# Last pair of rates computed between scans, and causal weights with two route matrices loaded one stage ahead

## The edit

State space: the series and the blend of the last rate group become seven single steps, one behind every fifth scan pair from the fifth on. The last gate block moves behind the first two scan inputs on TensorE; the last two gates and the last logarithm move behind the second decay pair on ScalarE. The last group's logarithm and series lie in the buffer of x, so the next x is loaded when the last rates are ready. The order of the three state buffers is turned, so that the first scan doesn't write over the gate weights.

Causal stage: its identity, mask, four weights and the first two latents are loaded in the linear stage, last in that stage's queue. The latent, the keys and the values come ahead of the turning of x. Routed stage: two of the eight route matrices are loaded in the causal stage, and the identity is that of the causal stage.

```diff
-        ln_sp = [more[:, 0:2, :], c_all[:, 8:10, :]]
-        ser_sp = [scaled_sb[:, 1, :, :, :].rearrange("p i t n -> p i (t n)"), more[:, 2:4, :]]
+        scaled_1 = scaled_sb[:, 1, :, :, :].rearrange("p i t n -> p i (t n)")
+        ln_sp = [more[:, 0:2, :], c_all[:, 8:10, :], more[:, 0:2, :], x_sb[:, 0:2, :]]
+        ser_sp = [scaled_1, more[:, 2:4, :], scaled_1, x_sb[:, 2:4, :]]
...
-        h, hc = h + [more[:, 0:2, :]], hc + [more[:, 2:4, :]]
+        h, hc = [more[:, 0:2, :]] + h, [more[:, 2:4, :]] + hc
...
-                gates(b, (6, 7))
+                gates(b, (6,))
                 start, end = NBLK * DUOS * b, NBLK * DUOS * (b + 1)
                 inputs(start)
                 inputs(start + 1)
+                gates(b, (7,))
...
-                    if g >= 2:
-                        act.wait_ge(dt_ready, NBLK // 2 * b + g - 1)
-                    act.activation(ln_sp[g % 2], e_sp[g], ACT.Ln, bias=1.0).then_inc(ln_done, 1)
+                    if g == 2:
+                        act.wait_ge(dt_ready, NBLK // 2 * b + 1)
+                    if g == 3:
+                        act.wait_ge(proj_full, at(b, "gate", NBLK - 1) + 1)
+                    act.activation(ln_sp[g], e_sp[g], ACT.Ln, bias=1.0).then_inc(ln_done, 1)
...
-                gated(b, 6)
-                gated(b, 7)
                 for g in range(start, end):
                     blk, j, n = parts(g)[1:]
-                    if g < start + 4:
+                    if g < start + RING:
                         act.wait_ge(dt_ready, NBLK // 2 * b + g - start + 1)
+                    if j == 0 and blk == 6:
+                        act.wait_ge(dt_ready, NBLK // 2 * (b + 1))
                     if g >= start + RING:
                         act.wait_ge(h_ready, 2 * (g - RING + 1))
                     for i in range(2):
                         c = blk * NSTATE + 2 * j + i
                         act.activation(decay[slot(g)][:, i, :], dt[:, blk, :], ACT.Exp, scale=a_sb[:, c:c + 1]).then_inc(decay_ready, 1)
                     if g == start + 1:
+                        gated(b, 6)
+                        gated(b, 7)
+                        logarithm(3)
...
+            def series(b, g, k):
+                e, ser = e_sp[g], ser_sp[g]
+                if k == 0:
+                    dve.wait_ge(exp_done, NBLK // 2 * b + g + 1)
+                    link(dve.tensor_scalar(ser, e, -1 / 4, 1 / 3, ALU.mult, ALU.add))
+                elif k == 1:
+                    link(dve.tensor_tensor(ser, ser, e, ALU.mult))
+                else:
+                    link(dve.scalar_tensor_tensor(out=ser, in0=ser, scalar=-1 / 2 if k == 2 else 1.0, in1=e,
+                                                  op0=ALU.add, op1=ALU.mult))
+
+            def softplus(b, g, k):
+                e, ln, pair = e_sp[g], ln_sp[g], dt[:, 2 * g:2 * g + 2, :]
+                if k == 0:
+                    dve.wait_ge(ln_done, NBLK // 2 * b + g + 1)
+                    link(dve.tensor_scalar(e, e, LOG1P_SMALL, None, ALU.is_lt))
+                elif k == 1:
+                    dve.memset(pause[:, :], 0.0)
+                    link(dve.copy_predicated(ln, e.bitcast(mybir.dt.int32), ser_sp[g]))
+                else:
+                    dve.scalar_tensor_tensor(out=pair, in0=pair, scalar=0.0, in1=ln,
+                                             op0=ALU.max, op1=ALU.add).then_inc(dt_ready, 1)
...
-                series(b, 0)
-                softplus(b, 0)
+                for k in range(4):
+                    series(b, 0, k)
+                for k in range(3):
+                    softplus(b, 0, k)
                 dve.wait_ge(dt_ready, NBLK // 2 * b + 1)
                 dt_u(NBLK * b)
-                series(b, 1)
-                series(b, 2)
-                softplus(b, 1)
-                softplus(b, 2)
-                series(b, 3)
+                for g in (1, 2):
+                    for k in range(4):
+                        series(b, g, k)
+                for g in (1, 2):
+                    for k in range(3):
+                        softplus(b, g, k)
                 start, end = NBLK * DUOS * b, NBLK * DUOS * (b + 1)
-                dve.wait_ge(proj_full, at(b, "gate", NBLK - 1) + 1)
+                late = 0
+                dve.wait_ge(dt_ready, NBLK // 2 * b + 3)
                 for g in range(start, end):
                     blk, j, n = parts(g)[1:]
-                    if g == start + 2:
-                        softplus(b, 3)
+                    if g == start + 1:
+                        dve.wait_ge(proj_full, at(b, "gate", NBLK - 1) + 1)
                     scan(g)
+                    if late < 7 and g - start == 4 + 5 * late:
+                        series(b, 3, late) if late < 4 else softplus(b, 3, late - 4)
+                        late += 1
                     if j == 2 and blk:
                         finish(n - 1)
                 finish(NBLK * b + NBLK - 1)
...
+            for name, src in kept_from:
+                sp.dma_start(kept[name], src).then_inc(kept_in, 16)
...
-        first = [("xT", i) for i in range(4)] + [("latT", i) for i in range(2)]
-        first += [(kind, i) for kind in ("k", "v", "q") for i in range(4)]
+        first = [("latT", i) for i in range(2)] + [(kind, i) for kind in ("k", "v", "xT", "q") for i in range(4)]
...
-            sp.dma_start(id_sb[:, :], ident).then_inc(id_in, 16)
             sp.dma_start(x_tok[:, 0:TB, :], x_in[0]).then_inc(x_loaded[0], 16)
-            sp.dma_start(lat[:, 0, :, :], ctx_rows[:, 0, 0:CAUSAL_KT, :]).then_inc(lat_loaded[0], 16)
-            for dst, src in ((wk_sb[:, :], wk), (wv_sb[:, :], wv), (wq_sb[:, :, :], wq), (mask_sb[:, :], mask), (wo_sb[:, :, :], wo)):
-                sp.dma_start(dst, src).then_inc(w_in, 16)
-            sp.dma_start(lat[:, 1, :, :], ctx_rows[:, 1, 0:CAUSAL_KT, :]).then_inc(lat_loaded[1], 16)
             sp.dma_start(x_tok[:, TB:2 * TB, :], x_in[1]).then_inc(x_loaded[1], 16)
+            for e in range(AHEAD):
+                sp.dma_start(route[:, e, :], w_route[:, e, :]).then_inc(route_in, 16)
...
-                    pe.wait_ge(w_in, 5 * 16)
...
-            sp.dma_start(route_sb[:, 0, :], w_route[:, 0, :]).then_inc(route_in[0], 16)
             sp.dma_start(b_route_sb[:, :], b_route.partition_broadcast(P)).then_inc(small_in, 16)
             sp.dma_start(lane_sb[:, :], lane).then_inc(small_in, 16)
-            for e in range(1, EXPERTS):
-                sp.dma_start(route_sb[:, e, :], w_route[:, e, :]).then_inc(route_in[e], 16)
+            for e in range(AHEAD, EXPERTS):
+                sp.dma_start(route_sb[e], w_route[:, e, :]).then_inc(route_in[e - AHEAD], 16)
```

More of the change, by code:

```diff
@@ L214, in _ @@
                 rows(c_all[:, 15:16, :], NSTATE + 15, 1, c_in[3])
-                sp.wait_ge(dt_ready, NBLK // 2 * (b + 1))
+                sp.wait_ge(dt_ready, NBLK // 2 * b + 2)
                 rows(c_all[:, 8:12, :], NSTATE + 8, 4, c_in[2])
                 if b + 1 < BATCH:
-                    sp.wait_ge(proj_full, at(b, "gate", NBLK - 1) + 1)
+                    sp.wait_ge(dt_ready, NBLK // 2 * (b + 1))
                     sp.dma_start(x_sb[:, :, :], xT[b + 1]).then_inc(x_in, 16)
@@ L409, in _ @@
                             biased(m)
-                for g in range(1, NBLK // 2):
+                for g in (1, 2):
                     logarithm(g)
@@ L485, in _ @@
                     if j == 0 and blk + 1 < NBLK:
-                        pool.wait_ge(dt_ready, NBLK // 2 * b + (1 if blk == 0 else NBLK // 2))
+                        pool.wait_ge(dt_ready, NBLK // 2 * b + (blk + 1) // 2 + 1)
                         if n >= 1:
@@ L1463, with linear_attention @@
 LIN_EPS = 1e-6
-def linear_attention(nc, x_in, wq, wk, wv, wo, bq, b_rows, decay_row, decay_col, same_head, ident, x_out):
+def linear_attention(nc, x_in, wq, wk, wv, wo, bq, b_rows, decay_row, decay_col, same_head, ident, x_out, kept, kept_from):
     with ExitStack() as ctx:
@@ L1518, in filled @@
             return ring[:, j % BANKS, :]
+        kept_in = s.sem("kept_in")
         block = ctx.enter_context(nc.Block())
@@ L1538, in _ @@
                 sp.dma_start(x_out[b], x_tok[:, TB * b:TB * b + TB, :]).then_inc(stored, 16)
+            sp.wait_ge(kept_in, 16 * len(kept_from))
             sp.wait_ge(stored, 16 * BATCH)
@@ L1732, with causal_attention @@
 CAUSAL_KT = SEQ // P
-def causal_attention(nc, x_in, ctx_rows, wq, wk, wv, wo, mask, ident, x_out):
+AHEAD = 2
+def causal_attention(nc, kept, x_in, ctx_rows, route, w_route, x_out):
     with ExitStack() as ctx:
@@ L1742, in causal_attention @@
         PT = 1664
-        wq_sb, wo_sb = s.sb("wq", [P, KD, D]), s.sb("wo", [P, KD, D])
-        wk_sb, wv_sb = s.sb("wk", [P, D]), s.sb("wv", [P, D])
-        id_sb, mask_sb = s.sb("id", [P, P]), s.sb("mask", [P, P])
+        wq_sb, wo_sb, wk_sb, wv_sb, id_sb, mask_sb, lat = (kept[n] for n in ("wq", "wo", "wk", "wv", "id", "mask", "lat"))
         x_tok = s.sb("x", [P, NT, D])
```

(44 more changed lines are left out.)

## The computation

```python
x = _layernorm(x + _L0_attn_ref(...))    # state space
x = _layernorm(x + _L0_xattn_ref(...))   # latent attention
x = _layernorm(x + _L0_ffn_ref(...))     # experts
x = _layernorm(x + _L1_attn_ref(...))    # linear attention
x = _layernorm(x + _L1_xattn_ref(...))   # causal attention on a latent
x = _layernorm(x + _L1_ffn_ref(...))     # routed heads

# state space: 1024 channels, 16 states
dt = softplus(ts @ dt_proj_w.T + dt_proj_b)          # the rates
dA, dBx = exp(dt[..., None] * A), (dt * uT)[..., None] * Bm[:, :, None, :]
h[t] = dA[t] * h[t - 1] + dBx[t]                     # the scan
y = einsum('bliN,blN->bli', h, Cm) + D * uT

# causal stage
qp, (k, v) = q @ Wq.T, split(latent_kv @ Wkv_expand.T, 2)
out = softmax(causal(qh @ kh.T / sqrt(32))) @ vh @ Wout.T

# routed heads
logits = x.reshape(b, 512 * 512) @ switch_w.T + switch_b   # 8 route matrices of 1 MB
gate, top_idx = top_k(softmax(logits), 2)
```

## Baseline

| | |
|---|---|
| median of three runs | 4560.58 us |
| profiled execution | 4560.94 us, span 4558.9 us |
| TensorE busy (PE) | 4204.2 us, 92% |
| VectorE busy (DVE) | 2365.3 us, 52% |
| ScalarE busy (ACT) | 1885.1 us, 41% |
| GpSimd busy (POOL) | 1414.8 us, 31% |
| mean granted TensorE clock | 0.961 |

### One profiled run, no edit

How to read it: one execution, slowest core, us unless ns; L and a number is a source line. 1 busy time by engine, 2 the same in 40 slices (tenths; PEclk the granted TensorE clock), 3 DMA queues, 4 the chain that set the end, 5 groups by cost and what they waited for, 6 DMA issues and landing times. The chain is left out here.

```text
span 4558.9 us, 43467 instructions
## 1 busy us (share of the span) xinstructions
PE 4204.2 (92%) x15383; PEld 2132.5 (47%) x15383; DVE 2365.3 (52%) x3342; ACT 1885.1 (41%) x4117; POOL 1414.8 (31%) x758
## 2 busy tenths in 40 slices
PE   8999999999979999999999999997799599799958
PEld 3654645645534444444444444443465244344423
DVE  6867858858634444544444445442200244467656
ACT  4956938939623333333333333332122110255522
POOL 1853826818622322232223222221133011000012
PEclk9999999999989999999999999998799799799979
DMA  2001001010031111111111111102633400100031
GB/s 112 12 29 55 1 37 47 1 65 10 10 123 43 37 41 34 34 57 34 34 34 54 33 34 34 43 29 76 209 67 67 171 10 19 68 22 10 10 137 42
DMA packets 57282, 226.51 MB, mean 50 GB/s; under 512 B 7984, under 2 KB 9776, under 8 KB 44784
## 3 DMA queue, kind: packets, MB, share of 16 engines
q1 hardware_dynamic: 46512, 201.78, 12.4%
q0 software_dynamic: 9120, 21.51, 2.5%
q10 hardware_dynamic: 1440, 0.45, 0.0%
HBM read 179.15 MB, written 44.56 MB: 49 GB/s over the span
## 5 line engine op out<-in xcount | busy, mean ns | idle before, releaser
L999 POOL TENSOR_TENSOR lat_prob<-lat_prob,lat_inv 128x1024 f32<-128x1024 f32 x256 | 479.2, 1893 | 1345.3 <-DVE lat_inv L1035 1345.3
L938 ACT ACTIVATE lat_prob<-lat_score,lat_nmax 128x1024 f32<-128x1024 f32 x256 | 285.2, 1114 | 448.3 <-DVE lat_nmax L1030 448.1
L484 POOL TENSOR_TENSOR ssm_w_in<-ssm_w_in,ssm_c_all 128x1024 f32<-128x1024 f32 x172 | 410.9, 2389 | 151.5 <-DVE ssm_w_in L521 145.8
L848 PE MATMUL lat_proj<-lat_probT,lat_kv 128*128 128x512 f32 x1024 | 453.0, 595 | 0.0
L521 DVE TENSOR_TENSOR_SCAN ssm_w_in<-ssm_work,ssm_proj 128x512 f32<-128x512 f32 x344 | 400.4, 1207 | 98.0 <-issue 84.8
L1041 DVE COPY lat_probT<-lat_turned 128x512 f32<-128x512 f32 x256 | 176.6, 690 | 465.2 <-PE lat_turned L884 465.2
L428 ACT ACTIVATE ssm_scaled<-ssm_dtuT,ssm_bT 128x128 f32<-128x128 f32 x1280 | 389.7, 388 | 26.2 <-PE ssm_proj L279 26.1
L1030 DVE TENSOR_REDUCE lat_nmax<-lat_score 128x1 f32<-128x1024 f32 x256 | 301.3, 1218 | 136.4 <-PE lat_score L872 136.4
L444 ACT ACTIVATE ssm_work<-ssm_dt,ssm_a 128x512 f32<-128x512 f32 x512 | 332.5, 710 | 31.0 <-DVE ssm_dt L560 22.7
L291 PE MATMUL ssm_proj<-ssm_w_in,ssm_id 128*128 128x512 f32 x688 | 328.2, 601 | 0.0
L884 PEld LDWEIGHTS lat_turned<-lat_id,lat_prob 128*128 128x128 f32 x2048 | 238.4, 142 | 168.9 <-issue 88.0
(11 more groups left out here) (315 smaller groups left out, 6369.6 us busy)
## 6 DMA issues: line engine op xcount, KB each, us to landing
lat_w_query<-in_lat_query SPq DMA_DIRECT2D x32, 512.0 KB, 3.4
lat_w_rank<-in_lat_rank SPq DMA_DIRECT2D x32, 448.0 KB, 3.3
ssm_c_all<-bc_rows SPq DMA_DIRECT2D x12, 1024.0 KB, 4.9
lat_w_wide<-in_lat_wide SPq DMA_DIRECT2D x32, 384.0 KB, 3.0
lat_fold_o<-folds SPq DMA_DIRECT2D x24, 512.0 KB, 3.6
moe_up_w<-in_moe_up SPq DMA_DIRECT2D x8, 1408.0 KB, 20.2
ssm_w_in<-in_ssm_in SPq DMA_DIRECT2D x5, 2048.0 KB, 7.8
rou_route<-in_route SPq DMA_DIRECT2D x8, 1024.0 KB, 15.7
```

Of the source, the lines that this page charges most:

```text
L484: pool.tensor_tensor(hc[slot(g)], h[slot(g)], c_all[:, 2 * j:2 * j + 2, :], ALU.mult).then_inc(hc_ready, 1)
L848: mm = pe.matmul(out, kv[:, b % 2, k, :], probT[:, h, k, :], start=(k == 0), stop=(k == KT - 1))
L938: act.activation(prob[:, q % 2, h, :], score[:, h, :, :].rearrange("p a n -> p (a n)"), ACT.Exp, bias=nmax[:, q, h:h + 1], accum_out=total ...
L999: pool.tensor_tensor(prob[:, q % 2, h, :], prob[:, q % 2, h, :], inv[:, q, h:h + 1].broadcast_to([P, CTX]), ALU.mult).then_inc(scaled, 1)
```

## On the chip

The edit saved 1.0% of the run time.

The changed kernel took 4511.63 us (median of five runs, 4510.32 to 4514.34) against 4560.52 us before: a ratio of 0.9898, 95% interval 0.9885 to 0.9912, a gain of 48.9 us. The forecast was 4533 us, a gain of 27 us.

The account below looks back on a forecast made before the run. VectorE was taken to set the pace up to the third scan pair, then ScalarE. State space 12 us (net 3 us times four sequences), causal 11 and routed 4 sum to 27 us: 4533 us, range 4512 to 4553.

Parts of the forecast that it names:

- The start of the scans: State space stage, head of the scans: third scan pair at about 414, some 6.5 us earlier, with ScalarE then in the way.
- The price of the seven steps: State space stage, later scans: what isn't absorbed of seven VectorE steps costs 0.5 us per step, 3.5 us per sequence.
- The way to the other side: State space: each step shifts all scans by 3 us, 21 us lost per sequence, about 4604 us; chance of slower 0.06.
- The causal stage: Causal stage head: TensorE's 4.9 us weight wait goes, keys and values (some 6 us) fill the x wait: 11 us.
- The routed stage: Routed stage head: of VectorE's 11.8 us wait, 8.0 is also for the rows; the rest mostly goes, 4 us.
- The loads that were moved: Stages ahead of the causal and routed ones: the extra loads stand last there and should cost nothing.

## Review

### Why the prediction was right in its direction and too small in its size

**The main cause.** The kernel became faster above all because the scans of each sequence begin 7.3 us earlier, right behind the last rate that they need at first, and because the work that stood there is free where it stands now. With the state space change alone the kernel took 4525.67 us against 4557.44 before, 31.8 us less; the whole change gained 48.9 us. In the trace, the time from the second sequence's first scan to the third's fell from 310.3 to 302.5 us (719.89 - 409.61 and 697.62 - 395.15). TensorE accounts for these 7.8 us: it is busy 297.0 of the 302.5 us, and it lost 10.1 us to idle time before and 5.4 after; its products, the same ones, took 3.1 us less. The state space stage gained 30.8 us where 12 were forecast. Of the 18.8 us between, 14 are the price put on the seven steps, and the rest is the start of the scans, sized a little too small.

**The start of the scans: right in its outcome, with one wait left out.** The forecast was that VectorE sets the pace up to the third pair of scans, that ScalarE would then be in the way, and that this pair would come 6.5 us earlier. It came 7.2 us earlier, counted from the last early rate (10.9 instead of 18.2 us), and VectorE waited 5.13 us for ScalarE's decays just there. What was left out: before the change, VectorE was done with the series at 406.67 us and then waited 2.95 us for ScalarE, which had been busy without a pause with the last logarithm, six gates, two table loads and the first scaling since 399.09 us. By these rows the moved gates and logarithm were needed as much as the moved series; no run moved one without the other. Nor does the third pair set the time any longer. With the four series steps put into the wait of 5.13 us, that pair came 1.5 us later against the first, and the kernel took 4513.71 us, no different within the intervals (ratios 0.9905 and 0.9898). What stayed the same there is TensorE's wait for ScalarE's scaled inputs, 4.31 and 4.32 us; behind it TensorE has next to no idle time (182.2 of 182.7 us busy from the third pair to the last). The last gate, a table load, the logarithm and the scaling on ScalarE lead up to its end.

ScalarE's table loads are 1.28 us each in the rows. The Trainium skill, ScalarE: Activation LUTs, What ACT_TABLE_LOAD costs, gives 1283 ns for the load, and the trace agrees. It adds about 1380 ns of drain to every switch; here the row ahead ends 0.02 us before a load (396.12 to 396.14) and the next gate starts 0.02 us behind it (397.42 to 397.44), so for this chain the measured 1.3 us per switch decides.

**The price of the seven steps: this term failed.** The prediction took 0.5 us for each of them, 3.5 us per sequence, 14 us in all, since GpSimd works nearly always and a step beside it would take 2 to 3 us. They cost nothing that can be measured. With six of the seven left out the kernel took 0.9905 of the time before, against 0.9898 with all of them, where 12 us less would have been due (4512.91 and 4511.63 us). The steps took 0.67 to 1.66 us. The price was put on VectorE's gaps, but a delay of VectorE costs time only when TensorE runs out of work, and with single steps it hardly does: from the third pair to the last it is busy 181.8 to 182.7 of 182.7 us in each of the four sequences. Two more things had been misread:

- The gaps of 0.26 us and more ahead of nearly every scan pair, and 1.1 to 1.55 us ahead of some, are short each, but VectorE can use them one after another: behind the step at 444.11 us the next two pairs follow without a gap, and the third has one of 0.60 us again.
- The steps of 2 to 3 us in the trace of before stood in a row in which GpSimd's work came first (416.01 us, ahead of the step of 3.23 us at 417.29). A single step right behind a scan starts ahead of GpSimd's next multiplication, and then it is that one which is longer: in the rows of the changed kernel 3.27 us beside the step at 444.11 us, and 2.36 us in the one ahead. The first row is from before, the others are from after.

```profile
416.01 3.41 POOL L484 TENSOR_TENSOR ssm_w_in<-ssm_w_in,ssm_c_all 128x1024 f32<-128x1024 f32 x1
...
441.68 2.36 POOL L491 TENSOR_TENSOR ssm_w_in<-ssm_w_in,ssm_c_all 128x1024 f32<-128x1024 f32 x1
444.27 3.27 POOL L491 TENSOR_TENSOR ssm_w_in<-ssm_w_in,ssm_c_all 128x1024 f32<-128x1024 f32 x1 [0.23 <-DVE ssm_w_in L528]
```

The Trainium skill, SBUF — State Buffer, SBUF: two separate sides, says that a VectorE instruction with two inputs from SBUF and a GpSimd instruction that reads SBUF share a pair of ports as an exclusive lock: whichever starts first has it for the whole instruction, and the other is blocked. The durations agree with that: the step at 444.11 kept its 1.20 us and GpSimd paid 0.9, while in a kernel with all seven steps in one row GpSimd was first (419.90 to 422.63) and VectorE's step took 3.27 us, ending 1.08 us behind it.

**The way to the other side: its mechanism exists, for a row and not for single steps.** It was that each of the seven steps shifts the whole chain of scans, 21 us per sequence. With all seven in one row behind the fifth pair, the kernel took 4546.49 us, some 8 us more per sequence, and the state space stage ended where it did before the change (1260.09 and 1260.51 us). So among the places tried it is the spreading, one step per five pairs, that makes them free. In that kernel TensorE stood idle for 6.30 us behind the row and lost another 1.8 us at the lower of its two clocks (granted 0.57 from 431.9 to 436.0 us), 8.1 us of the 8.0. That, and its 182.2 busy us of 182.7 in the changed kernel, shows that TensorE sets the pace of the scans. How long a row may be before TensorE runs out of work was not tried.

**The causal stage: right in size, partly by luck.** 11 us were predicted for a dropped wait of 4.9 us and some 6 us of keys and values moved into the wait of 13.9 us for x; the stage became 11.5 us shorter. TensorE's waits at its head fell from 18.7 us (13.85 and 4.85) to 8.46, which is 10.2 us, and the queries begin 9.1 us sooner, counted from the issue of x. But 8.5 of the 13.9 us were the change of stages, in which TensorE ran nothing in either kernel; only about 5 us of the wait could be filled. The keys and values took 9.5 us, not 6 (in the kernel before, 8.5), since the keys run for the most part at the lower of TensorE's two clocks after its 8.5 us of idle time (granted 0.57 from 3879.2 to 3887.0 us, and 1.00 behind): 6.19 us for the keys, 3.60 for the same number of products of the values. The two errors hid each other. The rest of the 11.5 us goes with TensorE's clock: its busy time in the stage is 411.4 us after and 413.1 before, at a mean granted 0.94 and 0.93. This share changes from one execution to the next: with the old code the stage took 453.74 and 462.63 us in two (granted 0.93 and 0.91), with the new 442.29 to 445.30 in three (0.94).

**The routed stage: mis-sized, 4 us predicted and 6.8 measured.** The wait of 8.0 us at its head was read as one for the rows. The rows had landed by 4371.16 us, when TensorE began to turn them, and VectorE began only at 4373.77: the first route matrix was the later one, and a second wait of 2.67 us followed for the second. With both matrices there, the last of the eight products starts 6.2 us sooner after the opening of the stage (21.9 us, 4343.59 - 4321.66, against 28.1, 4393.64 - 4365.55). The remaining 0.6 us is within what the stage varies: with the old code it took 193.46 and 191.57 us in two executions, with the new 186.52 to 187.31 in three. The loads of the causal and the routed stage have no run of their own; both sizes are read from traces.

**The loads that were moved cost nothing, as predicted.** The linear stage took 304.45 us with them and 306.07 without; with the same loads in two further kernels, 306.04 and 306.27 us. What the two route matrices cost the causal stage, where they are loaded now, no run separates.

### What to carry to other kernels

Work of an engine that isn't the bottleneck could here be taken out of a serial head and put into a steady loop for nothing, since it came in single steps with enough iterations between them; the same steps in one row cost most of their length. Read the cost of such a step on the engine that sets the pace, and ask whether it runs out of work, rather than whether the step fits into one gap of its own engine. Look at who starts first where two engines hold each other up. A wait that ends on two loads has to be checked against the time at which each landed before it is priced.

### What was not expected of the hardware

- Beside GpSimd, a VectorE step with two inputs in SBUF took 1.20 us when it started first, and another one of the same shape 3.27 us when GpSimd did; in the first case GpSimd's 2.36 us became 3.27.
- A row of VectorE steps with 9.9 us (419.74 to 429.60) between two scan pairs cost 8.0 us in that sequence, with three buffers for decays and states: 6.30 us in which TensorE stood idle, and 1.8 us more for its next twelve products, at a granted clock of 0.57.
- The causal stage with the same code took 453.74 and 462.63 us in two profiled executions, with a mean granted clock of 0.93 and 0.91 over the stage; with the changed code it took 442.29 to 445.30 us in three, with 0.94.
